# Hybrid eight-layer kernel: attention rewritten from one head at a time to four heads in two passes

## The chip, the cores and the metric

One core of one Trainium2 chip runs the whole program. The metric is the device time of one execution in microseconds, the median of several runs.

## The reference, cut to what matters

Eight layers follow each other on x of 4 sequences x 256 tokens x 256 features, each as x + layer(LN(x)): a time mix, a mixture of 8 experts, a state-space layer, a mixture of 8, grouped attention (ATTA), a mixture of 32 experts with top 4 (MOE1), grouped attention with ALiBi slopes (ATTB), and a second mixture of 32. The change is in the two attention layers:

```python
q = (x @ Wq).reshape(b, n, NUM_KV_GROUPS, GROUP_SIZE, HEAD_DIM)   # 4 groups x 4 heads x 16
k = (x @ Wk).reshape(b, n, NUM_KV_GROUPS, HEAD_DIM)
v = (x @ Wv).reshape(b, n, NUM_KV_GROUPS, HEAD_DIM)
scale = 1.0 / np.sqrt(HEAD_DIM).astype(np.float32)
scores = jnp.einsum('bqgsd,bkgd->bgsqk', q, k) * scale
# later keys masked, softmax over keys, times v, @ Wo + bo
```

All of it is fp32. ATTB adds slope x (key - query) to a score and takes head i with key group i % 4, where ATTA takes i // 4.

## The kernel before, in words

The program is written out by hand for each engine. Each engine runs its own list in order, and semaphores tie the lists together. PSUM is eight banks of 128 x 512 fp32. `claim` (a wait until the bank's last reader is done) and `filled` (a wait until a matmul group is complete) are on nearly every path.

**Stacks.** fp32 scores come from bf16 matmuls. `split` (DVE for sequence 0 of a layer, POOL for the others) takes q and k apart into three bf16 parts, SP writes the parts to HBM (`q_parts`, `k_parts`) and reads them back six times each, so that 96 rows of `Qs` and `Ks` hold the six products of parts that matter: one bf16 matmul with 96 rows in depth is a score in nearly fp32. ATTB has six more rows with the slopes. There are two buffers of each, and all of these DMAs stand in SP's list in the function `stack`.

**Main loop, 64 heads a layer.** For head j: `scores(j + 2)` makes 128 x 128 scores (first queries, first keys) and 128 x 256 (second queries, all keys), each with a matmul that adds the mask (L700 to L703). `maxima` on DVE takes the two row maxima (L1424, L1425). `exps` on ACT takes the exponentials (L1059, L1060). `turn(j)` transposes three squares on PE in fp32 (L711). `high` on ACT and `low` on DVE take the result apart into two fp16 parts (L1068, L1430). `values(j - 2)` multiplies by three bf16 parts of v, 15 matmuls of 17 columns (L729); the 17th column is the row sum. `context` on DVE divides (L1442, L1445).

**Work between heads.** `between` places, by the tables `NEXT` and `LAST`, the pieces of other sequences: LN transposes (L434), keys (L660), queries (L672) and values (L667) of the sequence two ahead, the transposes of the context and the output projection (L683) of the one behind. All of these use bank 0. The first two sequences of ATTA are begun inside the mixture before it, MOE0B, on PE after tiles 5 and 7 (`START`), those of ATTB after MOE1's blocks. MOE0B's expert matmuls are L497; DVE combines them (L1289 to L1295). The last four tiles of MOE1 are combined (L1594) inside ATTB's first sequence, by the table `COMBINE`.

```python
scores(0)
scores(1)
for j in range(B * HEADS):
    if j + 2 < B * HEADS:
        scores(j + 2)
    turn(j)
    if j >= 2:
        values(j - 2)
    between(j // HEADS, j % HEADS, work)
```

## Time and profile before

| what | value |
|---|---|
| median of 3 runs | 1016.36 us (1013.39 to 1016.45) |
| the profiled execution | 1014.78 us |
| its span | 1013.0 us |
| granted TensorE clock, mean | 0.835 of 2.4 GHz |
| instructions | 18673 |
| PE, DVE, ACT, POOL busy | 784.5, 602.6, 362.2, 345.2 us |

Times in all views count from the first instruction of the profiled execution. A matmul's busy time includes the way through its pipeline, so for the rate of a chain of matmuls the difference of two starts is read, not the duration. An fp32 matmul stands in the trace as two records, an fp32 transpose as one. PEclk 1.00 is 2.4 GHz, 0.50 is 1.2 GHz.

### The profile page before, as it was taken

How to read it: one execution, taken by the hardware profiler on the slowest of the kernel's cores; microseconds unless marked ns; L12 is line 12 of the kernel's file. 1: busy time of each engine (PE TensorE's matmuls, PEld its weight loads, DVE VectorE, ACT ScalarE, POOL GpSimd, SP SyncE). 2: the span in 40 equal slices, each digit the busy share in tenths (PEclk: the TensorE clock that was granted, in tenths of full speed). 3: DMA queues.
4: the chain of work that ended last, by engine and by line, in shares of the span. 5: the costliest groups of instructions: out<-in, count | busy, mean ns of one | idle time of the engine just before them, and what ended most of it. 6: DMA issues, size and time to landing. Idle time of an engine off the chain costs nothing.

```text
span 1013.0 us, 18673 instructions
## 1 busy us (share of the span) xinstructions
PE 784.5 (77%) x5662; PEld 581.7 (57%) x5662; DVE 602.6 (59%) x1729; ACT 362.2 (36%) x1090; POOL 345.2 (34%) x484
## 2 busy tenths in 40 slices
PE   3478999988778988989865999827789864999900
PEld 2355446666555444878753887505678752887600
DVE  6994664866554545777856444343887856444332
ACT  2211002652212000767731554302667731554300
POOL 4311002044320012422006665276522006665264
PEclk9775997979887988889965999955889965999955
DMA  8000000000006504434001668736433001568843
GB/s 321 2 1 1 1 1 0 1 1 1 1 1 249 125 0 63 73 49 61 23 22 30 176 182 150 131 94 127 76 49 61 23 22 31 164 187 149 129 115 102
DMA packets 60074, 75.79 MB, mean 75 GB/s; under 512 B 8528, under 2 KB 52568, under 8 KB 59364
## 3 DMA queue, kind: packets, MB, share of 16 engines
q1 hardware_dynamic: 50768, 49.46, 18.7%
q0 software_dynamic: 9216, 25.18, 13.0%
q8 instruction: 51, 0.84, 0.4%
q14 instruction: 39, 0.32, 0.1%
HBM read 50.75 MB, written 23.86 MB: 74 GB/s over the span
## 4 chain that ended last, share of the span: by engine, by line
PE 53%; DVE 21%; DMA 8%; issue 7%; ACT 5%; POOL 4%; SPq 1%; DVEq 0%; POOLq 0%; ACTq 0%
PE bank L497 11%; PE bank L837 7%; DMA late<-normed_x,tok 5%; PE bank L850 4%; PE bank L820 3%; POOL early L1744 2%; PE bank L545 2%; PE bank L711 2%; PE bank L582 2%; PE bank L683 2%; DMA early<-grouped_y,slot 2%; PE bank L672 2%; PE bank L729 2%; ACT late L1068 2%; DVE early L1533 2%
## 5 line engine op out<-in xcount | busy, mean ns | idle before, releaser
L1731 POOL DMA_INDIRECT late<-normed_x,tok x128 | 121.4, 948 | 76.1 <-PE bank L820 68.4
L1629 POOL TENSOR_TENSOR rstd<-ve,neghalf 128x2 f32<-128x2 f32 (+1 forms) x27 | 20.6, 762 | 329.9 <-DVE ve L1159 329.8
L497 PE MATMUL bank<-early,xT 128*128 128x512 f32 x256 | 118.8, 618 | 0.0
L837 PE MATMUL bank<-arena,late 128*128 x512 | 112.6, 344 | 0.4
L1561 DVE TENSOR_TENSOR late<-late,bank 128x96 f32<-128x96 f32 x128 | 32.6, 254 | 125.0 <-ACT late L1118 125.0
L877 ACT ACTIVATE xT<-bank 128x256 f32<-128x256 f32 x64 | 24.5, 390 | 214.5 <-PE bank L434 214.1
L837 PEld LDWEIGHTS bank<-arena,late 128*128 128x128 f32 x512 | 82.5, 194 | 9.9 <-issue 7.8
L1430 DVE TENSOR_TENSOR late<-bank,late 128x384 f16<-128x384 f32 x128 | 71.2, 556 | 25.9 <-ACT late L1068 25.5
L1112 ACT ACTIVATE late<-bank 128x256 f32<-128x256 f32 x128 | 49.2, 384 | 103.4 <-PE bank L820 103.4
L497 PEld LDWEIGHTS bank<-early,xT 128*128 128x128 f32 x256 | 49.4, 198 | 60.2 <-issue 52.2
L711 PE MATMUL bank<-mats,late 128*128 128x128 f32 x384 | 71.7, 300 | 11.7 <-ACT late L1060 11.3
L729 PE MATMUL bank<-vt,late 128*128 128x17 bf16 x1920 | 68.5, 172 | 15.4 <-DVE late L1445 14.8
L729 PEld LDWEIGHTS bank<-vt,late 128*128 128x128 f16 x1920 | 68.2, 98 | 19.1 <-issue 16.1
L1744 POOL DMA_INDIRECT early<-grouped_y,slot x64 | 61.1, 955 | 46.4 <-DMA grouped_y<-late 27.9
L850 PE MATMUL bank<-arena,late 96*128 x256 | 76.7, 382 | 0.0
L434 PE MATMUL bank<-mats,xn 128*128 128x128 f32 x128 | 32.3, 365 | 55.7 <-DVE xn L1164 42.0
L1068 ACT ACTIVATE late<-bank 128x384 f16<-128x384 f32 x128 | 63.8, 498 | 24.0 <-PE bank L711 23.5
L820 PE MATMUL bank<-mats,late 128*128 128x128 f32 x256 | 52.7, 288 | 12.4 <-DMA late<-normed_x,tok 11.9
L1060 ACT ACTIVATE late<-bank,nmax 128x256 f32<-128x256 f32 x128 | 61.1, 477 | 0.0
L1594 DVE SCALAR_TENSOR_TENSOR X<-early,wts,X 128x256 f32<-128x256 f32 x64 | 32.0, 500 | 46.7 <-DMA early<-grouped_y,slot 45.1
L1289 DVE SCALAR_TENSOR_TENSOR acc<-bank,cmb,acc 128x256 f32<-128x256 f32 x96 | 41.6, 479 | 29.0 <-PE bank L497 28.8
L1566 DVE COPY late<-bank 128x256 f32<-128x256 f32 x128 | 54.4, 425 | 2.9 <-PE bank L850 1.4
(238 smaller groups left out, 1670.8 us busy)
## 6 DMA issues: line engine op xcount, KB each, us to landing
grouped_y<-late SPq DMA_DIRECT2D x128, 128.0 KB, 3.0
arena<-in_gu_w SPq DMA_DIRECT2D x1, 6144.0 KB, 19.1
early<-q_parts SPq DMA_DIRECT2D x48, 128.0 KB, 5.3
arena<-in_dn_w SPq DMA_DIRECT2D x1, 3072.0 KB, 32.5
q_parts<-late SPq DMA_DIRECT2D x16, 192.0 KB, 2.1
early<-in_f_w SPq DMA_DIRECT2D x1, 2048.0 KB
normed_x<-xn SPq DMA_DIRECT2D x16, 128.0 KB, 1.8
late<-normed_x,tok POOLq DMA_INDIRECT x128, 3.7
```

What stands on the lines that cost most here:

```text
L497: ins = mm(p[:, :], xcols(t)[:, c, :], f0_w[:, c, pair * 512:(pair + 1) * 512], start=(c == 0), stop=(c == DC - 1))
L711: ins = nc.tensor.transpose(p[:, c * P:(c + 1) * P], pexp[:, n % 3, c * P:(c + 1) * P], ident)
L729: ins = mm(bank[bk][:, lo:lo + VW], w[:, n % 3, c * P:(c + 1) * P], vt[:, seq % 3, l, h * NG + g, :], start=(k == 0), stop=(k == len(todo) ...
L820: ins = nc.tensor.transpose(bank[k][:, i * P:(i + 1) * P], xb[:, c % 4, i * P:(i + 1) * P], ident)
L837: ins = mm(bank[2 + k][:, 0:2 * FI], xbT[:, k, i, :], gu_w[:, i, bass.ds(e, 2 * FI)], start=(i == 0), stop=(i == DC - 1))
L850: mm(bank[6 + k][:, 0:D], hT[:, k, :], dn_w[:, bass.ds(e, D)], start=True, stop=True).then_inc(s["down"], 1)
L1060: nc.scalar.activation(pexp[:, n % 3, P:3 * P], p[:, P:3 * P], ACT.Exp, bias=nmax[:, n % 4, 1:2]).then_inc(as_["exp"], 1)
L1068: nc.scalar.activation(p_hi[:, n % 3, :], filled_bank(("turn", n))[:, 0:3 * P], ACT.Copy).then_inc(as_["hi"], 1)
L1430: V.tensor_tensor(p_lo[:, n % 3, :], filled_bank(("turn", n))[:, 0:3 * P], p_hi[:, n % 3, :], ALU.subtract).then_inc(as_["lo"], 1)
L1566: V.tensor_copy(yb[:, c % NXB, :], bank[6 + k][:, 0:D]).then_inc(s["yb"], 1)
L1731: G.indirect_dma_start(out=xb[:, j % NXB, :], out_offset=None, in_=xn_d[:], in_offset=bass.IndirectOffsetOnAxis(ap=tok[:, j:j + 1], axis=0 ...
L1744: G.indirect_dma_start(out=yg[:, i % NYG, :], out_offset=None, in_=yg_d[:], in_offset=bass.IndirectOffsetOnAxis(ap=slot[:, i:i + 1], axis= ...
```

## The change

Per step, four heads that share a key group ("a group"; 16 groups a layer) are done at once, in two passes.

- **Pass 1, `peak`**: in three fills of a bank (first queries x first keys, second queries x first keys in a bank fill of its own, second queries x second keys), 128 x 128 scores of four heads, queries on partitions. Their maxima (`maxima`, three reductions of 128 x 512 on DVE) are made into two bf16 rows, transposed (`turn_peaks`), copied by ACT and written by two small DMAs of SP (`peaks`) into two more rows of `Qs`.
- **Pass 2, `score`**: the same products with keys on partitions, with the maximum subtracted by the two rows. ACT takes exp of 128 x 512 straight into fp32 tiles (`pT0`, `pT1`). Nothing is transposed or taken apart after it.
- **`values`**: four fp32 matmuls a group, v as the stationary operand with 32 columns (16 of v, 16 of ones), moving operands of 512, 512, 256 and 256 columns, output on partitions 32 x (0 to 3) of one bank. `unload` (ACT), `turn_out` (PE) and `context` (DVE) turn and divide the result, two groups at a time. Wo's rows are reordered to fit. v is no longer taken apart.
- **Stacks**: three buffers in place of two; key stacks of sequences 2 and 3 go out on POOL's queue; SP's list has the small `peaks` DMAs between its query stacks.
- **Order of the loops in the diff**: PE's main loop, then DVE's, then SP's.
- **Starts**: `START` begins ATTA's first sequences after MOE0B's tiles 3 to 6; DVE splits sequence 0 after tile 5 (was 6). Work uses two banks in turn.

```diff
-        START = {5: 0, 7: 1}
+        START = {3: (0, (1,)), 4: (0, (2, 3)), 5: (1, (1,)), 6: (1, (2, 3))}
...
-        COMBINE = {0: 4, 1: 5, 12: 6, 14: 7}
+        COMBINE = {0: (4, 5), 3: (6, 7)}
...
+                def peak(i, f):
...
+                    if f != 1:
+                        mm(p[:, :].rearrange("p (x k) -> p x k", k=P), ident_b[:, :],
+                           mask_b[:, :].unsqueeze(1).to_broadcast([P, NS, P]), start=True, stop=False)
+                    for x, i_ in enumerate(hs_):
+                        ins = mm(p[:, x * P:(x + 1) * P], q_[0:K1, i_, queries], k_[:, keys],
+                                 start=(f == 1), stop=(f == 1 or x == NS - 1))
...
+                def score(i, f):
+                    if f == 0:
+                        pe.wait_ge(nm_in[n % 2], 16 * MAXROWS * (n // 2 + 1))
...
+                def values(i):
...
+                    to = [p[(2 * (g % 2) + x) * VW:(2 * (g % 2) + x + 1) * VW, :] for x in range(2)]
+                    for x in range(2):
+                        mm(to[x], vt[:, seq % 3, g, :], pT0[:, n % 2, 2 * x:2 * x + 2, :], start=True, stop=False)
+                    for x in range(2):
+                        ins = mm(to[x].rearrange("p (i q) -> p i q", q=T)[:, :, P:T], vt[:, seq % 3, NG + g, :],
+                                 pT1[:, n % 2, 2 * x:2 * x + 2, :], start=False, stop=True)
...
+                for i in range(GROUPS):
+                    if i + 1 < GROUPS:
+                        turn_peaks(i + 1)
+                    for f in range(FILLS):
+                        if i + 2 < GROUPS:
+                            peak(i + 2, f)
+                        score(i, f)
+                    if i >= 1:
+                        values(i - 1)
+                    between(i // NG, i % NG, work)
...
+                for i in range(GROUPS):
+                    b, g = i // NG, i % NG
+                    if b + AHEAD_SEQ < B and g == 1:
+                        ln_norm(layer, pair(b + AHEAD_SEQ))
+                    if i + 2 < GROUPS:
+                        maxima(i + 2)
+                    if layer == ATTB and i in COMBINE:
+                        for t in COMBINE[i]:
+                            combine(MOE1, t)
+                    between(b, g, work)
...
+                for b in range(AHEAD_SEQ):
+                    seq = r * B + b
+                    out_keys(sp, nc.sync, seq)
+                    for c in range(DC):
+                        out_queries(seq, c)
+                    stacked_keys(sp, nc.sync, layer, seq)
+                    stacked_queries(seq)
+                for i in range(GROUPS):
+                    peaks(i)
+                    b, g = i // NG, i % NG
+                    nxt = r * B + b + AHEAD_SEQ
+                    if b + AHEAD_SEQ < B and g == 3:
+                        for c in range(DC):
+                            out_queries(nxt, c)
+                    if 1 <= b and b - 1 + AHEAD_SEQ < B and g == 0:
+                        stacked_queries(nxt - 1)
```

PE, one head of the main loop of ATTA before (`bank<-early` is a score out of the stacks, `mats,late` the transposes of the exponentials, `vt,late` the products with v):

```order
L700 MATMUL bank<-early 128x128
L701 MATMUL bank<-mask_b,ident_b 128x128
L702 MATMUL bank<-early 128x256
L703 MATMUL bank<-mask_b,ident_b 128x128
L711 MATMUL bank<-mats,late 128x128 x3
L729 MATMUL bank<-vt,late 128x17 x15
```

And one group of four heads in the changed kernel, with bank numbers (L787 `turn_peaks`, L773 and L776 `peak`, L799 to L806 `score`):

```order
L787 MATMUL bank5<-ident_b,nm_b 8x128 x2
L773 MATMUL bank1<-mask_b,ident_b 128x512
L776 MATMUL bank1<-early 128x128 x4
L799 MATMUL bank3<-early 128x512
L801 MATMUL bank3<-ident_b,mask_b 128x2x128
L776 MATMUL bank2<-early 128x128 x4
L799 MATMUL bank4<-early 128x512
L801 MATMUL bank4<-ident_b,mask_b 128x2x128
L773 MATMUL bank1<-mask_b,ident_b 128x512
L776 MATMUL bank1<-early 128x128 x4
L804 MATMUL bank3<-early 128x512
L806 MATMUL bank3<-ident_b,mask_b 128x512
```

This is ATTA's group 0, for which `values` does not run yet; in every later group its two rows, L822 and L824 with two matmuls each, come next. Four times 22 matmuls and transposes have become 26, with the fp32 transposes gone and wide fp32 products in place of narrow bf16 ones.

SP's list in ATTB before, the last sequence's stacks and what follows them (`early<-q_parts` is one read of the query stack, `normed_x` belongs to the layer after):

```order
L1819 DMA k_parts<-late 64x3x256
L1822 DMA q_parts<-late 128x3x256 x2
L1830 DMA early<-k_parts 16x4x256 x6
L1833 DMA early<-q_parts 16x16x256 x6
L1845 DMA normed_x<-xn 128x256 x8
```

And in the changed kernel, from sequence 1 of ATTB on:

```order
L455 DMA k_parts<-late 64x3x256
L1949 DMA q_parts<-late 128x3x256 x2
L482 DMA early<-in_al_q 6x4096
L484 DMA early<-in_al_k 8x1024
L472 DMA early<-k_parts 16x4x256 x6
L1956 DMA early<-q_parts 16x16x256 x6
L1964 DMA early<-nmT 1x4x256 x8
L1949 DMA q_parts<-late 128x3x256 x2
L1964 DMA early<-nmT 1x4x256 x2
L1956 DMA early<-q_parts 16x16x256 x6
```

The rows of maxima (`early<-nmT`, two a group) stand behind both sequences' stacks, and again behind the query parts and the query stack of each later sequence.

## Rows read from the trace of the kernel before

**Rows 1.** The page: its head
```profile
span 1013.0 us, 18673 instructions
```
**Rows 2.** Windows: stretch, its length, busy (x instructions) by engine, clock, DMA share, GB/s
```profile
406.17:515.00 108.83, 97.06 (x1516) 85.57 (x1516) 83.86 (x243) 76.93 (x217) 23.43 (x46) 0.90 0.29 48
702.64:819.00 116.36, 98.34 (x1516) 86.38 (x1516) 91.73 (x259) 78.59 (x218) 32.66 (x54) 0.87 0.30 51
```
**Rows 3.** Chain of waits around ATTA: start, length, what
```profile
353.03 7.06 PE bank L497 x16
...
374.68 2.09 PE bank L672 x4
...
399.12 7.00 DMA early<-q_parts
406.17 0.29 PE bank L700
```
**Rows 4.** Timeline of one head in ATTA, 484 us on: start, length, engine, line
```profile
484.23 0.22 PE L701 MATMUL bank<-mask_b,ident_b 128*128 128x128 bf16 x1
...
484.24 0.28 DVE L1424 TENSOR_REDUCE nmax<-bank 128x1 f32<-128x128 f32 x1
...
484.29 0.27 PE L702 MATMUL bank<-early 96*128 96x256 bf16 x1
...
484.40 0.22 PE L703 MATMUL bank<-mask_b,ident_b 128*128 128x128 bf16 x1
484.43 0.41 DVE L1425 TENSOR_REDUCE nmax<-bank 128x1 f32<-128x256 f32 x1
...
484.77 0.56 DVE L1430 TENSOR_TENSOR late<-bank,late 128x384 f16<-128x384 f32 x1
484.82 0.53 PE L729 MATMUL bank<-vt,late 128*128 128x17 bf16 x15
484.88 0.37 ACT L1059 ACTIVATE late<-bank,nmax 128x128 f32<-128x128 f32 x1
485.15 0.47 ACT L1060 ACTIVATE late<-bank,nmax 128x256 f32<-128x256 f32 x1
...
485.51 0.49 ACT L1068 ACTIVATE late<-bank 128x384 f16<-128x384 f32 x1
```
**Rows 5.** Weight load beside fp32 matmuls, and four N=256 fp32 records at full clock
```profile
388.68 0.19 PEld L497 LDWEIGHTS bank<-early,xT 128*128 128x128 f32 x1 [0.24 <-issue]
...
452.96 0.96 PE bank L672 x4
```
**Rows 6.** End of MOE0B on DVE; the first sequence after MOE1 on PE
```profile
398.14 0.42 DVE L1295 TENSOR_TENSOR X<-acc 128x256 f32<-128x256 f32 x1
...
681.39 2.07 PE L672 MATMUL bank<-xT,at_q 128*128 128x256 f32 x4 [0.47 <-ACT late L1033]
```
**Rows 7.** SP's queue at ATTB's start
```profile
700.75 2.89 SPq L1822 DMA_DIRECT2D q_parts<-late  x2
703.74 2.78 SPq L1830 DMA_DIRECT2D early<-k_parts  x6
706.57 2.88 SPq L1833 DMA_DIRECT2D early<-q_parts  x6
```
**Rows 8.** DMA issues: queue, count, size, median us from issue to landing
```profile
q_parts<-late SPq DMA_DIRECT2D x16, 192.0 KB, 2.1
...
early<-k_parts SPq DMA_DIRECT2D x48, 32.0 KB, 1.9
```
**Rows 9.** Windows, columns as in rows 2: a stall, and the DMA load of a query stack
```profile
434.00:436.00 2.00, 0.43 (x5) 0.19 (x3) 1.89 (x6) 1.85 (x6) 0.04 (x1) 0.95 0.12 29
436.00:438.00 2.00, 1.11 (x21) 1.08 (x22) 1.15 (x3) 0.07 (x1) 0.00 (x0) 0.50 0.35 100
...
444.00:446.00 2.00, 2.00 (x30) 1.78 (x28) 1.51 (x4) 1.86 (x7) 0.00 (x0) 1.00 0.00 0
...
712.00:714.00 2.00, 0.05 (x1) 0.05 (x1) 1.90 (x7) 0.84 (x3) 0.00 (x0) 0.57 1.12 96
```

More of the change, by code:

```diff
@@ L525, in moe0 @@
                     if t in START and attention_next(layer):
-                        attention(layer + 1, start=START[t])
+                        attention(layer + 1, *START[t])
             def mamba():
@@ new lines, in peak @@
+                    if g == 0 and f == 0:
+                        pe.wait_ge(*keys_in(seq))
+                        pe.wait_ge(*queries_in(seq))
+                        if b < SETS:
+                            pe.wait_ge(w_in[f"rows{set_of(seq)}"], 16 if layer == ATTA else 48)
+                    q_, k_, hs_ = Qs[set_of(seq)], Ks[set_of(seq)][0:K1, g, :], heads_of(layer, g)
+                    bk = P1_BANKS[(FILLS * n + f) % 2]
+                    p = claim(pe, bk, ("peak", FILLS * n + f), (as_["nmax"], FILLS * n + f + 1))
@@ L734, in attention @@
                 if start is not None:
-                    for i in sorted(NEXT):
-                        work(NEXT[i][0], start, NEXT[i][1])
+                    for g in parts:
+                        for name, h in NEXT[g]:
+                            work(name, start, h)
                     return
-                scores(0)
-                scores(1)
-                for j in range(B * HEADS):
-                    if j + 2 < B * HEADS:
-                        scores(j + 2)
-                    turn(j)
-                    if j >= 2:
-                        values(j - 2)
-                    between(j // HEADS, j % HEADS, work)
-                    if j // HEADS == B - 1 and j % HEADS in TURN_NEXT and moe_next(layer):
-                        ln_T(layer + 1, TURN_NEXT[j % HEADS], 0)
@@ L754, in moe1 @@
+                values(GROUPS - 1)
+                for name, h in FINAL:
+                    work(name, B - 1, h)
             def moe1(layer):
@@ L1018, in mamba, with attention, work @@
                             xT_copy(layer + 1, k)
-            def attention(layer, start=None):
+            def attention(layer, start=None, parts=sorted(NEXT)):
                 r = (layer - ATTA) // 2
-                def work(name, b, h, bk=0):
+                def work(name, b, h):
                     t = b * HALVES + h
@@ L1070, in attention, with unload @@
+                def unload(b, h):
+                    seq = r * B + b
+                    k = HALVES * seq + h
+                    act.wait_ge(*filled(("av", NG * seq + 2 * h + 1)))
+                    if k >= 1:
+                        act.wait_ge(*filled(("out", k - 1)))
+                    nc.scalar.activation(cu, filled_bank(("av", NG * seq + 2 * h + 1))[:, :], ACT.Copy).then_inc(as_["cu"], 1)
                 if start is not None:
-                    for i in sorted(NEXT):
-                        work(NEXT[i][0], start, NEXT[i][1])
+                    for g in parts:
+                        for name, h in NEXT[g]:
+                            work(name, start, h)
@@ L1073, in attention @@
                     return
-                exps(0)
-                for j in range(B * HEADS):
-                    if j + 1 < B * HEADS:
-                        exps(j + 1)
-                    high(j)
-                    between(j // HEADS, j % HEADS, work)
-                    if j // HEADS == B - 1 and j % HEADS in TURN_NEXT and moe_next(layer):
-                        xT_copy(layer + 1, TURN_NEXT[j % HEADS])
-                for name, h, bk in FINAL:
-                    work(name, B - 1, h, bk)
+                peaks_turned(0)
@@ new lines, in attention @@
+                for i in range(GROUPS):
+                    b, g = i // NG, i % NG
+                    if i + 1 < GROUPS:
+                        peaks_turned(i + 1)
+                    exps(i)
+                    between(b, g, work)
+                    if b == B - 1 and moe_next(layer):
+                        for t in TURN_EARLY.get(g, ()):
+                            xT_copy(layer + 1, t)
+                    if g == 0 and b >= 1:
+                        unload(b - 1, 1)
+                    if g == 2:
+                        unload(b, 0)
@@ L1085, in moe1 @@
+                unload(B - 1, 1)
+                for name, h in FINAL:
+                    work(name, B - 1, h)
             def moe1(layer):
```

496 lines of the change are left out of this document (284 added, 212 removed).

## Prediction

> **What bounds the kernel now.** I read the windows first. ATTA runs from 406.2 to 515.0 us, ATTB from 702.6 to 819.0: 108.8 and 116.4 us out of a span of 1013.0 [rows 1, 2], and all the rest is left almost as it is. In both PE is busy for some 85 to 90%, DVE and ACT for 68 to 79% by sums in which one instruction overlaps the next. The timeline of one head then gives the rates: on ACT 0.27 us from start to start after 128 columns and 0.36 after 256; on DVE 0.19 after 128 and 0.34 after 256; one head came about every 1.0 to 1.3 us, with all three engines nearly full [rows 4]. The chain of waits shows what starts ATTA: MOE0B's last two tiles, one sequence's work between them, then 7.0 us until the query stack has landed [rows 3]. Last, a stall at 434 us: PE 0.43 of 2 us busy, the granted clock 1.2 GHz in the next window and 2.4 GHz again by 444 [rows 9].
>
> **PE per group of four heads, at 2.4 GHz.** N=128 in bf16 takes 0.06 us, N=256 0.11 [rows 4], so N=512 0.22. Pass 1: 2 x 0.22 + 12 x 0.06 = 1.16. Pass 2: 4 x 0.22 + 2 x 0.11 = 1.10. Turning the maxima 0.12. Then values. An fp32 matmul is two records of 7.06/16 = 0.44 at N=512 [rows 3] and 0.96/4 = 0.24 at N=256 [rows 5]; four matmuls one after another are 4 x 0.44 + 4 x 0.24 = 2.72. Here they go in turn to different output partitions, 32 array columns each. No row shows whether two such matmuls run at once, so the ends are 2.72 (never) and 1.36 (always two). If only matmuls on the same columns wait for each other and the start order is kept, the second record of the first runs beside the first record of the second, and the four need 3 x 0.44 + 2 x 0.24 = 1.80. I take 1.80: the nearest row of two instructions at once is the weight load, 0.19 of it wholly beside a matmul whose weights it doesn't touch [rows 5]. So a group is 4.18, or 5.10 if values are serial. Before, four heads needed 4 x (0.29 for scores and masks, some 0.33 for three transposes, 0.53 for 15 matmuls of values [rows 4]) = about 4.6: PE gains little, and loses if serial.
>
> The Trainium skill (TensorEngine Tiling (Array Packing), Key Properties) says that tiles of the array run in parallel, and TensorE: Matmul & The Clock Gate, in its part on packing small matmuls, gives 2.38 times for three column tiles. By that values would cost near 1.8; no run here shows it yet.
>
> **DVE and ACT per group.** DVE: three reductions of 512, by the slope 0.19 + 3 x 0.15 = 0.64 each, and three tiny operations of some 0.2: 2.5, against 4 x (0.19 + 0.34 + 0.56) = 4.4. ACT: three exps of 0.27 + 3 x 0.09 = 0.54, the copy of the maxima 0.35, half an unload 0.3: 2.3, against 4 x 1.0. Both fall behind PE, which becomes the bound. v's splitting goes: on POOL it was hidden, on DVE it stood ahead of the LN of the next sequence at ATTB's start (below).
>
> **The loop of a layer.** 16 x 4.18 less the peaks of two groups, done before it (2.3): 64.6. Beside it PE has, inside the loop, the work for two new sequences, each 4 transposes of half a 0.24 record, keys and two queries of 0.96 [rows 5] and values of about the same: 8.6 in all; for the three sequences behind, transposes and projections, 10.1; the next layer's transposes 0.9. Loop: 84.2 (serial values: 98.9).
>
> **The start of ATTA.** The sequences' work moves ahead and alternates two banks, so that the three waits for ACT's copies within a sequence go, and with them the drop to 1.2 GHz, at which queries took 2.09 in place of 0.96 [rows 3, 5]; one such wait, 0.47, stands in [rows 6]. From 353.0: tiles 4 to 7 are 4 x 7.7, two transposing steps 1.0, two sequences 2 x 3.9: PE is free at 392.6, not 406.2. But DVE still combines tile 7, which ended at 398.6, 3.7 after PE's last expert [rows 6]: 396.3 now; then maxima 2.6, turn and copy 0.7, two DMA issues 0.6, and the landing of a small DMA, bounded by the 1.9 of a key stack and the 2.1 of a larger one [rows 8]. First score at about 402, 4 earlier than before; the stacks have landed by then.
>
> **The start of ATTB.** First scores came at 702.6 [rows 2]. The alternation saves about 1 and v's missing split about 2: PE's first peaks at some 699.7, and SP's queue moves up as much. But SP issues the first maxima only behind the stacks of sequence 1: query parts out by 703.6 - 3 = 700.6 [rows 7], the constant rows and the key stack 2.8 + 0.7, the query stack issued from some 704.5. In the trace that stack was issued at 706.6 [rows 7] and the DMA engines were still full until about 713.5, seven later [rows 9]. So the first maxima land at 711.5, and the first score is at 711.8, 9 later than now. Queued behind the waiting score on PE is the third group's peak, on DVE its maxima, and behind these the combines of MOE1's tiles 4 and 5 that the next sequence needs: +3, an estimate between 0 and the 7.6 by which ATTB, with the same combines, is longer than ATTA now [rows 2].
>
> **Stalls and the tail.** Twice a layer SP waits for query parts and sends 6 x 128 KB before the next maxima. Parts take 2.1 to land [rows 8] and the stack 7 (above), against a group of 4.2: two maxima per late sequence come some 2 late, two such sequences a layer, and the clock may fall each time. I take 8 a layer, between 0 and 20.  After each start PE has been idle: 6 us at half clock, +3. Tail: unload, turn, divide, turn, copy, project, add: 0.7 + 0.6 + 1.1 + 1.1 + 0.4 + 2.4 + 0.5 = 6.8.
>
> **The sum.** ATTA ends at 402 + 84.2 + 3 + 8 + 6.8 = 504.0, 11.0 earlier. ATTB in today's times ends at 711.8 + 84.2 + 3 + 3 + 8 + 6.8 = 816.8, 2.2 earlier. That is -13 on an execution of 1014.8, whose median stands at 1016.4, 1.6 above it: about 1002.
>
> **Rivals.** (1) Column groups don't run at once. Then the loop is 98.9, stalls 4, since PE asks later: ATTA 514.7 (-0.3), ATTB 827.5 (+8.5), in all +8: 1023, slower. For it: no row shows two matmuls at once. It decides above some 2.3 us for the values of a group, where the sum reaches zero. (2) Maxima behind the stacks. If every stall costs the clock too, as at 434 [rows 9], 20 a layer in place of 8: +24, so 1026. For it: SP's list, and a PE that is less busy now than before; against it: maxima are made one group ahead, 4.2 us, and need some 3.3. (3) Better than summed: stalls hidden (0 a layer) and values near 1.4 (-7 a layer): -16 -14, so 972 to 985. For it: DVE and ACT have 40% of slack, which fills gaps that today's loop can't. (4) The change of START does nothing, because DVE's combine of tile 7 ends ATTA's start anyway: 1002 + 4, within the range.
>
> **Chances.** The forecast 0.44, rival 1 0.25, rival 2 0.13, rival 3 0.11, the places between that end near nothing 0.07. The range holds the forecast, rival 1 with a few us above it, most of rival 2 and the near part of rival 3: 978 to 1031. Two executions of this kernel can't be told apart within 0.3%. Faster 0.56 (the forecast, rival 3 and a little of the rest), same 0.09, slower 0.35.
>
> **What would show it.** Values: the four matmuls of a group (eight records) take 1.8 us from first to last at 2.4 GHz if right, 2.7 if rival 1 is. ATTA's first score at 402, ATTB's some 12 us after its first peak. ATTA 102 long from its first score to its end. PE the engine with the least slack, DVE and ACT under 70%. Few windows at 1.2 GHz within the loops; were there ten or more us of them per layer, rival 2 holds. It is wrong as a whole if a group takes PE over 5 us without stalls, or if ACT or DVE wait less than PE.

## The result and the profile after

The changed kernel takes 1042.63 us (median of 4 runs, 1039.27 to 1048.49) where the kernel before took 1014.88 beside it on the same chip (1012.43 to 1016.45). The ratio is 1.0282, with a 95% interval from 1.0229 to 1.0335: **slower by 2.8%**. The forecast was 1002 us, which is faster, with a range of 978 to 1031; the result lies outside it.

The page of the changed kernel, its span and the busy time of the engines:

```profile
span 1041.4 us, 14421 instructions
...
PE 784.1 (75%) x3870; PEld 508.5 (49%) x3870; DVE 552.6 (53%) x1546; ACT 298.3 (29%) x850; POOL 344.7 (33%) x475
```

Some 4,250 instructions are gone, DVE has 50 us and ACT 64 us less to do than before, and PE is busy as long. The two layers are longer nevertheless. Windows of the changed kernel: each layer from its first peak to its first score, and from there to its end (us, then busy us and records of PE, PEld (the weight loads), DVE, ACT and POOL, granted clock, DMA share, GB/s):

```profile
392.40:405.90 13.50, 5.35 (x37) 2.83 (x35) 6.52 (x16) 0.74 (x2) 0.00 (x0) 0.60 0.70 94
405.90:524.91 119.01, 99.29 (x583) 49.36 (x584) 55.42 (x143) 44.42 (x94) 22.20 (x38) 0.89 0.21 31
709.97:724.28 14.31, 6.62 (x37) 3.49 (x38) 5.66 (x13) 0.75 (x2) 0.28 (x1) 0.50 0.69 103
724.28:847.33 123.05, 97.38 (x586) 48.12 (x586) 62.87 (x159) 45.42 (x96) 30.33 (x47) 0.89 0.24 39
```

Against [rows 2]: ATTA was 108.8 us from its first score to its end with 97.1 of them busy on PE; it is 119.0 with 99.3 busy. ATTB was 116.4 with 98.3; it is 123.1 with 97.4. The next table takes these lengths apart, both kernels counted to the end of a layer's last addition (some 0.4 us behind the ends in [rows 2]). "Waits" are PE's idle times of the timeline, "half clock" is an estimate, half of PE's busy time in the stretches at 1.2 GHz, and "rest" is what is left, PE's work at full clock:

| layer | us | waits | half clock | rest |
|---|---|---|---|---|
| ATTA before | 109.2 | 11.3 | 10.4 | 87.5 |
| ATTA changed | 119.0 | 19.4 | 12.5 | 87.1 |
| ATTB before | 116.8 | 17.2 | 12.5 | 87.1 |
| ATTB changed | 123.1 | 25.5 | 10.4 | 87.2 |

So PE's work is what it was, the half clock was there before too, and what has grown is the waiting, by 8 us a layer. Ahead of each first score there is now also a stretch in which PE is mostly idle. DVE is busy for 47% of ATTA, and yet PE waits for it. What PE waits for, over the whole execution (releaser: us in total, times, longest); L799 is a group's first score, L773 a fill of peaks that begins with the mask, L787 the turning of the maxima:

```profile
PE bank L799 <- DMA early<-nmT: 21.0, 6, 4.3
PE bank L773 <- DVE nm L1549: 16.4, 12, 4.7
...
PE bank L787 <- DVE nm_b L1556: 7.2, 7, 1.4
...
PE bank L773 <- DMA early<-q_parts: 3.6, 1, 3.6
PE bank L787 <- DVE late L1569: 3.5, 1, 3.5
```

The chain that ended last holds the first kind six times, once at the start of each layer and twice a layer where a late sequence's query stack is sent (start us, us, what):

```profile
400.27 5.58 DMA early<-nmT
...
437.36 6.49 DMA early<-nmT
...
472.23 6.03 DMA early<-nmT
...
718.76 5.47 DMA early<-nmT
...
762.10 7.34 DMA early<-nmT
...
796.55 5.53 DMA early<-nmT
```

Two rows of maxima, 2 KB each, take 5.5 to 7.3 us to arrive. The second kind of wait has this look. Timeline of DVE, POOL and PE at 427 us (start us, us, engine, line, operation, idle time before it):

```profile
427.94 0.64 DVE L428 CAST late<-late 128x256 bf16<-128x256 f32 x1
428.50 0.40 POOL L428 CAST late<-late 128x256 bf16<-128x256 f32 x1
428.62 0.55 DVE L429 TENSOR_TENSOR late<-late 128x256 bf16<-128x256 f32 x1
428.97 0.72 POOL L429 TENSOR_TENSOR late<-late 128x256 bf16<-128x256 f32 x1
429.09 0.68 DVE L1549 TENSOR_REDUCE nm<-bank 128x4 f32<-128x512 f32 x1
429.69 0.67 DVE L1549 TENSOR_REDUCE nm_far<-bank 128x4 f32<-128x512 f32 x1
...
429.83 0.39 PE L773 MATMUL bank<-mask_b,ident_b 128*128 128x512 bf16 x1 [1.85 <-DVE nm L1549]
```

DVE splits a late sequence's second query half and the reductions stand behind it in its list. The third fill of a group needs the bank that the first of these reductions frees, so PE waits 1.85 us. The clock falls at every start and around some of these waits, not all: it is at 1.2 GHz behind those that end at 443.9 us (4.34 long) and 463.5 (1.85), and stays at 2.4 GHz behind those that end at 429.8 (1.85) and 478.3 (2.72). Windows of PE, 2 us each (busy us, granted clock, DMA share, GB/s):

```profile
396.00:398.00 2.00, 1.77 (x11) 0.50 0.17 47
...
416.00:418.00 2.00, 2.00 (x9) 0.50 0.00 0
418.00:420.00 2.00, 1.86 (x14) 0.72 0.00 0
420.00:422.00 2.00, 2.00 (x19) 1.00 0.04 10
...
430.00:432.00 2.00, 2.00 (x15) 1.00 0.59 143
...
442.00:444.00 2.00, 0.10 (x1) 0.75 0.05 4
444.00:446.00 2.00, 2.00 (x9) 0.50 0.00 0
```

From about 395 to 419 us, 443 to 450, 464 to 467 and 522 to 525 PE runs at 1.2 GHz: 27 us of these lie behind ATTA's first score, and with the waits in them taken out they lengthen PE's work by some 12 us.

### The profile page after: what moved, and what is told of

It is laid out like the page before. It is cut to its first block, busy times and chain, and to the rows that moved or that the text cites. A ratio compares the mean times of both kernels' runs of the same rounds, so it can differ in the third digit from the quotient of the medians.

```text
span 1041.4 us, 14421 instructions
## 1 busy us (share of the span) xinstructions
PE 784.1 (75%) x3870; PEld 508.5 (49%) x3870; DVE 552.6 (53%) x1546; ACT 298.3 (29%) x850; POOL 344.7 (33%) x475
## 3 DMA queue, kind: packets, MB, share of 16 engines
q0 software_dynamic: 10272, 26.43, 13.8%
## 4 chain that ended last, share of the span: by engine, by line
PE 52%; DVE 19%; DMA 13%; issue 5%; POOL 5%; SPq 4%; ACT 2%; DVEq 0%; POOLq 0%; ACTq 0%
PE bank L562 10%; PE bank L938 7%; DMA late<-normed_x,tok 5%; PE bank L951 4%; DMA early<-nmT 4%; PE bank L822 3%; PE bank L921 3%; POOL early L1878 2%; PE bank L610 2%; DMA early<-grouped_y,slot 2%; PE bank L647 2%; PE bank L756 2%; SPq L1956 2%; DVE early L1658 2%; DVE st L1274 1%
## 5 line engine op out<-in xcount | busy, mean ns | idle before, releaser
L1171 ACT ACTIVATE late<-bank 128x512 f32<-128x512 f32 x96 | 54.5, 598 | 65.7 <-PE bank L806 32.7
L1549 DVE TENSOR_REDUCE nm<-bank 128x4 f32<-128x512 f32 x64 | 44.2, 690 | 51.6 <-PE bank L776 49.2
L921 PE MATMUL bank<-mats,late 128*128 128x128 f32 x256 | 52.7, 288 | 12.8 <-DMA late<-normed_x,tok 12.2
L499 PEld LDWEIGHTS bank<-mats,xn 128*128 128x128 f32 x128 | 18.8, 183 | 67.9 <-DVE xn L1284 40.9
L921 PEld LDWEIGHTS bank<-mats,late 128*128 128x128 f32 x256 | 33.8, 145 | 36.0 <-DMA late<-normed_x,tok 25.8
L1238 ACT ACTIVATE late<-bank 128x96 f32<-128x96 f32 x128 | 32.0, 250 | 47.7 <-PE bank L938 47.7
L773 PE MATMUL bank<-mask_b,ident_b 128*128 128x512 bf16 x64 | 28.9, 451 | 20.0 <-DVE nm L1549 16.4
## 6 DMA issues: line engine op xcount, KB each, us to landing
arena<-in_gu_w SPq DMA_DIRECT2D x1, 6144.0 KB, 19.4
```

The costliest lines, as they stand in the source:

```text
L499: ins = nc.tensor.transpose(p[:, c * P:(c + 1) * P], xn[:, t, c * P:(c + 1) * P], ident)
L921: ins = nc.tensor.transpose(bank[k][:, i * P:(i + 1) * P], xb[:, c % 4, i * P:(i + 1) * P], ident)
L1171: nc.scalar.activation(to, filled_bank(("score", FILLS * n + f))[:, :].rearrange("p (x q) -> p x q", q=P if f == 2 else T), ACT.Exp).then_ ...
L1549: V.tensor_reduce(to, filled_bank(("peak", FILLS * n + f))[:, :].rearrange("p (x k) -> p x k", k=P), AX_X, ALU.max, negate=True).then_inc( ...
```

## The experiments

All times are medians of 4 runs (10 for e18) beside runs of the kernel before (medians from 1010.3 to 1012.5); the changed kernel stands at ratio 1.0282, and runs are compared by their ratios. The two parts of a layer's length are read from each profiled execution: from the first matmul of a peak on the stacks (L776, in ATTB 0.4 us behind the mask with which the window above begins) to the first score, and from there to the end. With the same code ahead of it, ATTA's first peak came between 387 and 393 us in these executions, so lengths are compared, not ends.

| run | us | ratio [95%] | ATTA | ATTB |
|---|---|---|---|---|
| the change | 1042.6 | 1.0282 [1.0229, 1.0335] | 13.5 + 119.0 | 13.9 + 123.0 |
| e1 first rows first | 1034.0 | 1.0219 [1.0148, 1.0290] | 9.5 + 119.8 | 9.7 + 125.0 |
| e2 late queries on POOL | 1033.8 | 1.0242 [1.0168, 1.0316] | 13.0 + 114.8 | 14.3 + 125.7 |
| e3 no wait for rows | 1021.8 | 1.0112 [1.0057, 1.0168] | 9.5 + 110.2 | 9.7 + 119.5 |
| e4 one pass | 944.6 | 0.9355 [0.9303, 0.9407] | 0 + 84.9 | 0 + 89.5 |
| e5 same columns in turn | 1038.4 | 1.0249 [1.0213, 1.0284] | 12.3 + 118.6 | 13.8 + 124.4 |
| e6 split on POOL | 1040.9 | 1.0265 [1.0233, 1.0297] | 12.3 + 118.7 | 14.3 + 126.1 |
| e7 START as before | 1048.5 | 1.0345 [1.0297, 1.0394] | 12.4 + 118.6 | 13.8 + 125.1 |
| e8 busy until first score | 1034.1 | 1.0256 [1.0181, 1.0331] | 11.7 + 115.4 | 13.3 + 122.5 |
| e9 pass 1 unread | 987.6 | 0.9744 [0.9716, 0.9772] | 2.4 + 104.1 | 4.2 + 103.3 |
| e11 before, no maxima | 996.1 | 0.9865 [0.9816, 0.9914] | 102.1 | 108.1 |
| e12 combines first | 1032.1 | 1.0182 [1.0149, 1.0216] | 13.1 + 120.0 | 13.5 + 116.9 |
| e13 = e1 + e2 + e12 | 1029.4 | 1.0175 [1.0119, 1.0232] | 9.5 + 116.4 | 9.7 + 123.6 |
| e14 values one after another | 1063.3 | 1.0525 [1.0475, 1.0575] | 13.0 + 131.2 | 13.5 + 138.8 |
| e15 one pass, four banks | 926.6 | 0.9161 [0.9132, 0.9190] | 0 + 77.6 | 0 + 79.9 |
| e16 = e15, START as before | 938.9 | 0.9275 [0.9234, 0.9317] | 0 + 80.4 | 0 + 81.8 |
| e17 = e13 + e8 | 1026.6 | 1.0145 [1.0092, 1.0199] | 11.6 + 109.0 | 13.2 + 119.4 |
| e18 = e17, half of each peak read | 1016.4 | 1.0058 [1.0032, 1.0083] | 10.8 + 109.7 | 12.3 + 114.1 |
| e19 = e17 + e6 | 1026.8 | 1.0154 [1.0119, 1.0188] | 11.6 + 114.9 | 13.0 + 116.5 |

**The rows on SP's queue (e1, e2, e3).** In e1 SP sends the maxima of the first two groups ahead of sequence 1's stacks:

```diff
                     for c in range(DC):
                         out_queries(seq, c)
+                    if b == 1:
+                        peaks(0)
+                        peaks(1)
                     stacked_keys(sp, nc.sync, layer, seq)
```

> Edit: at the start of each attention layer SP sends the maxima rows of groups 0 and 1 before the key and query stacks of sequence 1, not behind them; nothing else. Theory A (rows queue behind stacks): the first score comes 3 to 5 us earlier in ATTA (405.9 now) and 6 to 9 us earlier in ATTB, in all 8 to 14 us less than the changed kernel's 1042.6, so 1029 to 1035. Theory B (the loop is bound by its own chain of maxima, DVE and clock, and a late start is absorbed, because sequence 1's stacks then come later and group 4's peak waits for them): within 4 us of 1042.6.

In e2 the query parts and stacks of sequences 2 and 3 go to POOL's queue, where their key stacks are:

```diff
                         out_keys(pool, G, r * B + nxt)
+                        for c in range(DC):
+                            out_queries(pool, G, r * B + nxt, c)
                         stacked_keys(pool, G, layer, r * B + nxt)
+                        stacked_queries(pool, G, layer, r * B + nxt)
```

> Edit: query parts and query stacks of sequences 2 and 3 go out on POOL's queue, so that SP's queue holds only maxima rows in the loop. Theory A, queue order: PE's waits for rows of 2.7 and 4.3 us in the loop go, and with them some of the 1.2 GHz stretches: 8 to 16 us less, 1027 to 1035. Theory A', the DMA engines are full whoever issues: the waits stay at 2 to 4 us each and the time stays within 4 us of 1042.6. Theory B: also within 4 us, but with the waits gone and others (DVE maxima) in their place.

In e3 the rows are made but never sent, and pass 2 subtracts no maximum:

```diff
-                    if f == 0:
-                        pe.wait_ge(nm_in[n % 2], 16 * MAXROWS * (n // 2 + 1))
-                    k_ = Ks[set_of(seq)][0:K2, g, :]
+                    k_ = Ks[set_of(seq)][0:K1, g, :]
...
-                    peaks(i)
```

> Edit: the maxima are still made, turned and copied, but no row is sent by DMA, pass 2 does not wait for any, and does not subtract a maximum (the softmax is the same in exact arithmetic). Theory A: all waits for rows go, 9 to 12 us per layer with the start, and the clock drops behind them: 25 to 35 us less, 1008 to 1018, about the kernel before. Theory B: PE then waits for DVE's reductions and ACT's exponentials instead: only 5 to 12 us less, 1030 to 1038.

e1 takes 4 us from each start and nothing from the loops; for ATTB 6 to 9 had been expected. In e2 the waits for rows inside ATTA's loop fall from 7.1 us to 1.3, and ATTA from 119.0 to 114.8; ATTB doesn't get shorter, since its waits for DVE grow. By the medians neither is told apart from the change (the intervals overlap); the traces show what they do. e3, where nothing waits for rows, is 1.7% below the change, between its two theories: some 17 us are the rows' DMA. The Trainium skill (DMA: Bandwidth & Descriptors, Queues, rings and completion order) says that a DMA engine takes one queue's descriptors in order and goes round between the queues; e2 agrees: the late query stacks are still 6 x 128 KB, but sent on another queue they hold the rows up for 1.3 us in ATTA's loop in place of 7.1.

**Pass 1 (e4, e9, e11, e15).** e4 leaves pass 1 out on all engines; no maximum is subtracted. e9 keeps the peaks' matmuls on PE, with nobody to read them (no reductions, no turning, no rows). e11 is the kernel before with a constant 4 subtracted in place of the row maxima. e15 is e4 with the scores on four banks:

```diff
-        P1_BANKS, P2_BANKS, WORK_BANKS = (1, 2), (3, 4), (0, 5)
+        P1_BANKS, P2_BANKS, WORK_BANKS = (1, 2), (3, 4, 1, 2), (0, 5)
...
-                    bk = P2_BANKS[(FILLS * n + f) % 2]
+                    bk = P2_BANKS[(FILLS * n + f) % 4]
```

> Edit: pass 1 is left out altogether, with maxima, turning and rows; scores are computed once, with keys on partitions, without subtracting a maximum. It takes 1.28 us of PE and 2.5 us of DVE from each of 32 groups beside the waits. Theory A: 1.28 x 32 = 41 us less than e3, so 970 to 980. Theory B (maxima chain is the bound): more than that below the changed kernel in one step, 60 to 75 us, so 968 to 982, with e3 giving little of it.

> Pass 1 stays on PE with all its matmuls, but nothing reads it: DVE's reductions, the turning of the maxima, ACT's copy and the DMA of the rows are left out, and pass 2 subtracts no maximum. It splits the 77 us between the run without the rows' DMA (1021.8) and the run without pass 1 (944.6). Theory (waits for DVE's reductions, and the clock that falls behind them, are most of it): PE's share is 32 x 1.16 = 37 us, less what of it fills the waits for ACT's exponentials (some 15 us in the run without pass 1): 965 to 982. Rival (it is PE's own work, larger than summed from starts): over 1000.

> The kernel before, without its row maxima: DVE's two reductions a head are left out and the exponentials subtract a constant 4 in place of the maximum. It is what the run without pass 1 (944.6) has to be held against. Theory (before, a head takes 1.0 to 1.3 us because PE, ACT and DVE are all nearly full, so that taking 0.53 us a head from DVE leaves PE and ACT as bounds): 128 x 0 to 0.15 us, 993 to 1012. Rival (the maxima stand in the chain from scores to exponentials, and the three score banks make that chain the bound): 25 to 45 us faster, 965 to 990.

> Without pass 1 (left out altogether; no maximum is subtracted), and the scores go round four PSUM banks, the two of the peaks among them, not two. Theory (in the run without pass 1 PE waited 16.4 us, 29 times, for ACT's exponential to free a score bank): those waits go, PE then bounds at some 2.8 us a group against ACT's 2.3: 10 to 16 us faster than 944.6, 928 to 935. Rival (ACT is by then the bound, so the wait moves to the values' wait for the exponentials): 940 to 947.

e4 went far below what either theory allowed, 77 us under e3. e9, which came out a little above its theory's range, splits that, by the ratios. Between e9 and e4 lie 39 us, the price of the peaks' matmuls (37 by the prediction's 1.16 a group; the waits are others in the two runs, so the match is rough). The 37 us between e3 and e9 are the turning on PE, some 7 by the 0.2 us a group between starts in the timeline, and what comes from DVE's reductions: waiting for them and half clock. Of this the sum had only 3 us, for ATTB's combines. With the 17 of e3 that makes some 47 us of waiting and half clock for a maximum; in the kernel before, the maxima cost 14 (e11). In e4 PE still waited for ACT to free a score bank:

```profile
PE bank L807 <- ACT late L1163: 16.4, 29, 1.6
```

and e15, with no such wait left, takes 18 to 20 us less, a little more than expected. It beats both kernels, by 8.4% the one before, and e11 by 7%. It subtracts no maximum: with these inputs the exponentials stay in range, which a kernel for other inputs could not rely on.

**Array columns (e5, e14).** e5 changes only the order of a group's four values matmuls; e14 also writes both halves to the same 32 output partitions (one half's results are lost):

```diff
-                    to = [p[(2 * (g % 2) + x) * VW:(2 * (g % 2) + x + 1) * VW, :] for x in range(2)]
+                    to = [p[2 * (g % 2) * VW:(2 * (g % 2) + 1) * VW, :] for x in range(2)]
...
                         mm(to[x], vt[:, seq % 3, g, :], pT0[:, n % 2, 2 * x:2 * x + 2, :], start=True, stop=False)
-                    for x in range(2):
```

> Values of a group in another order: both matmuls on the first 32 array columns, then both on the next 32, in place of one and one in turn. Theory (column groups run at once when they alternate; values were measured at 1.41 us a group): an fp32 matmul of two records has to wait for the one before it on its own columns, so x=0 N=512, x=0 N=256 now run one after another and only the second pair can overlap the tail of the first. Serial 4 records of 0.22 to 0.44 give up to 2.72 a group; if neighbours still overlap, some 1.8 to 2.0. 32 groups x 0.4 to 1.3 us: 13 to 40 us longer than the change, 1055 to 1080. Rival (the overlap comes from somewhere else, each record of an fp32 matmul on M=32 is simply short): no difference, 1042 within 4.

> Both halves of a group's values are written to the same 32 output partitions, one accumulation after the other, so that they use the same array columns (the second half's results are lost). It prices the first rival of the prediction. Theory (matmuls on different columns overlap, on the same they don't): eight records one after another, 4 x 0.44 + 4 x 0.22 = 2.7 us a group against the 1.41 measured: 32 x 1.3 = 42, of which 0 to 15 vanish in waits that PE has anyway: 1063 to 1085. Rival (the records overlap whatever their columns): 1036 to 1045.

A group's values at 2.4 GHz, first in the change, then in e14:

```profile
421.92 1.05 PE L822 MATMUL bank<-late,vt 128*32 128x512 f32 x4
422.81 0.60 PE L824 MATMUL bank<-late,vt 128*32 128x256 f32 x4
423.34 1.08 PE L726 MATMUL bank<-xT,at_k 128*64 128x256 f32 x4
```

```profile
482.30 1.04 PE L822 MATMUL bank<-late,vt 128*32 128x512 f32 x2
483.18 0.59 PE L823 MATMUL bank<-late,vt 128*32 128x256 f32 x2
483.61 1.02 PE L822 MATMUL bank<-late,vt 128*32 128x512 f32 x2
484.47 0.59 PE L823 MATMUL bank<-late,vt 128*32 128x256 f32 x2
485.00 0.66 PE L746 MATMUL bank<-mats,late 128*128 128x128 f32 x4
```

From the first start to the next other matmul it is 1.42 us against 2.70, the prediction's two ends (1.36 and 2.72). So on different columns two run at once throughout, on the same columns they follow each other. (Columns and output partitions go together in this kernel; no run separates them.) That costs 2.4% over the change, 25 us, rather than 32 x 1.28 = 41: the rest disappears in waits. e5's order made no difference, against its first theory. Its trace shows how:

```profile
479.74 1.06 PE L822 MATMUL bank<-late,vt 128*32 128x512 f32 x4
480.62 0.61 PE L823 MATMUL bank<-late,vt 128*32 128x256 f32 x4
```

**The clock after the start (e8).** PE runs 32 matmuls of 512 columns into a free bank ahead of each layer's first score, which nothing reads:

```diff
+                        if f > 0:
+                            warm(4)
...
+                        if i == 0 and f == 0:
+                            warm(16)
                         score(i, f)
```

> Between the peaks of the first three groups of each layer PE runs 32 matmuls of 512 columns that nothing reads (4 after each second and third fill of the first two groups, 16 ahead of the first score), so that it is not idle while the reductions and the rows' DMA go on. Theory (the half clock from 395 to 419 and from 712 to about 733 comes from PE's idleness at the start): with PE busy the clock stays at 2.4 GHz, and of the 13 us at half clock after each first score half, 6 or 7, is saved, less 0 to 2 for matmuls that stand in the way: 8 to 13 us faster than the change, 1028 to 1033. Rival (the clock falls all the same, and the added matmuls delay the first groups): 1041 to 1050.

Windows of e8's ATTA, columns as above:

```profile
389.31:401.28 11.97, 10.62 (x71) 5.04 (x70) 6.78 (x16) 0.74 (x2) 0.00 (x0) 1.00 0.79 112
401.28:516.69 115.41, 93.32 (x587) 47.48 (x586) 54.24 (x143) 44.19 (x95) 22.20 (x38) 0.94 0.22 32
```

PE is busy for 10.6 of 12.0 us and the clock stays at 2.4 GHz, where its mean was 0.60 of that in the change. The loop has 6.0 us less of busy PE and 2.6 more of waiting: part of the saved time goes to waits for the rows (1.3 more) and for DVE (0.9 more). ATTB's first peak still comes at 1.2 GHz; it gains 1 us. By the ratios the gain (0.3%) is not separated from nothing.

**DVE's other work in front of the reductions (e6, e12).** e6 moves the late split from DVE to POOL; e12 combines MOE1's tiles 4 and 5 before the third group's maxima:

```diff
                 maxima(0)
                 maxima(1)
+                if layer == ATTB:
+                    for t in COMBINE[0]:
+                        combine(MOE1, t)
```

> The second half of the query split of sequences 2 and 3 goes from DVE back to POOL. Theory (DVE late with the maxima gates PE's peak banks): the waits of 1.85 us at 429.8 and 463.5 in ATTA and 752.0 and 787.8 in ATTB, each right after that split, go, and with the later one of each layer the 3.5 us at half clock: 2 x (3.7 + 1.7) = 11, less what POOL's longer split makes the query stack late (0 to 3 a layer): 5 to 11 us faster than the change, 1032 to 1037. Rival (the query stack is what matters: POOL's split ends later, the stack lands later, and the rows of maxima behind it on SP's queue are later by as much): no gain or slower, 1042 to 1050.

> DVE combines MOE1's tiles 4 and 5 ahead of the third group's maxima in ATTB, where DVE stood idle for 4.5 us before the first score, and not behind them. Theory (the combines delay the maxima of the fourth group, 4.74 us of PE idle at 736, at half clock, and 3.51 at 759): both waits shrink by the 4.4 us that the combines take, and full clock may come back earlier: 4 to 9 us faster than the change, 1034 to 1039. Rival (the gathered rows of tiles 4 and 5 have not landed by then, so DVE waits with the third group's maxima behind it): 1042 to 1047.

Of the edits that keep pass 1 whole, rows included, e12 is the one that is separated from the change alone: 1.0% below it, ATTB's loop 6.1 us shorter. It shows that DVE's combines ahead of the reductions cost time. e6 gains nothing, as its rival had it: PE's waits for the reductions fall from 16.4 to 9.0 us and those for the rows rise from 21.0 to 27.6.

**START (e7, e16).** The table START is put back, with DVE's first split after tile 6:

```diff
-        START = {3: (0, (1,)), 4: (0, (2, 3)), 5: (1, (1,)), 6: (1, (2, 3))}
+        START = {5: (0, (1, 2, 3)), 7: (1, (1, 2, 3))}
```

> The changed kernel with START as before: both sequences of ATTA begun inside MOE0B after tiles 5 and 7, and DVE's split of the first one after tile 6. Theory (the earlier start brought PE's first peak forward by about what was summed, 13 us): ATTA's first peak is some 8 to 12 us after MOE0B's last expert again, ATTA's end moves as much, and nothing of it is lost later: 1041 plus 7 to 12, 1048 to 1053. Rival (rival 4 of the prediction: DVE's combine of tile 7 and the rows of maxima set the first score, so START does nothing): 1038 to 1045.

> The run without pass 1 and with four score banks, with START as before. Theory (with no maxima to wait for, PE can begin scores as soon as the stack is there, so the whole 8 to 12 us of the earlier start are seen): 8 to 13 us slower than the run with four banks. Rival (as in the changed kernel, whatever that shows, because the stacks of the first sequence set the start): within 3 us of it.

In e7 PE's first peak comes at 400.3 us in place of 387 to 393, and the first score at 412.7 where the change and e5 have 405.9 and 399.9. The median is 6 us above the change, inside overlapping intervals; on the one-pass kernel the same edit costs 12 us, clearly. So START works. In the prediction it was worth some 4 us, since DVE's combine was to hold the first score; on the changed kernel its worth isn't separated from that.

**Together (e13, e17, e18, e19).** e13 has e1, e2 and e12; e17 adds the matmuls of e8; e18 lets the reductions read 64 of each 128 keys (so the shift is the maximum over half the keys); e19 adds e6 to e17.

> Three edits together, all with pass 1 kept: the first two groups' rows ahead of sequence 1's stacks on SP's queue, query parts and stacks of sequences 2 and 3 on POOL's queue, MOE1's tiles 4 and 5 combined ahead of the third group's maxima. One by one they gave 0.6, 0.4 and 1.0% against the change. Theory (three separate waits, so the gains add): 2.0% in all, 1.008 of before, 1017 to 1024. Rival (they shorten the same chain, DVE's reductions stay the limit behind each): 1026 to 1033.

> The three edits of the run at 1.0175 of before and the matmuls that nothing reads ahead of the first score, pass 1 kept. Theory (the three edits stopped adding up because the half clock after each start, some 20 us a layer there, remained): at full clock 20 us of half clock give 8 or 9 a layer, less 2 for matmuls in the way: 12 to 16 us faster than 1029, so 1013 to 1018, near the kernel before. Rival (DVE's reductions, not the clock, set the pace once rows and queries are out of the way): 1024 to 1031.

```diff
-                        V.tensor_reduce(to, filled_bank(...)[:, :].rearrange("p (x k) -> p x k", k=P), AX_X,
+                        V.tensor_reduce(to, filled_bank(...)[:, :].rearrange("p (x k) -> p x k", k=P)[:, :, 0:P // 2], AX_X,
```

> On top of the three edits and the matmuls that nothing reads: DVE's reductions read 64 of each 128 keys, so the shift is the maximum over half the keys only; PE's matmuls are all there. A reduction should take 0.69 - 256 x 1.2 ns = some 0.4 us in place of 0.69. Theory R (the rate of the reductions sets PE's pace in pass 1): 96 reductions x 0.3 = 28 us less DVE time; more than 12 us of it show, against the run at 1.0145 of before: below 1014. Theory B (DVE's bursts of other work, splits and combines, in front of the reductions are what PE waits for, in six places): 2 to 8 us, 1018 to 1024.

> On top of the three edits and the matmuls that nothing reads: the second half of the query split of sequences 2 and 3 on POOL. Alone it gave nothing, since the rows' DMA waits rose from 21 to 28 us; with query stacks off SP's queue that can't happen. Theory B (DVE's bursts): the four waits of 1.86 us (424.7, 454.4, 730.4, 766.9 in the run at 1.0145) go, 4 x 1.86 = 7.4 and the half clock behind some of them: 6 to 11 us faster, 1015 to 1020. Theory R (rate of the reductions) or late stacks: within 3 us of 1026.

e13 is no better than e12 alone, and e17 is within its interval: the rivals held both times. What the unread matmuls do is seen in ATTA's loop, which has 7 us at 1.2 GHz in e17 and 24 in e13, and is 7.4 us shorter, of which 2.2 are lost again ahead of the first score. In e13 ATTB's loop is as long as in the change (123.6): it begins 4 us earlier, at half clock, and runs into DVE's combines of tiles 6 and 7 (3.98 us at 756.9, 3.50 at 745.3). e18's result, 9 us below e17, lies between its two theories: DVE is busy 26 us less with reductions, but PE's waits for them are 17.3 us against 17.6. e19 came out as its second theory had it, at e17's time. The split is off DVE, and in ATTA this stands in its place (DVE, then POOL ahead of it, then PE):

```profile
432.34 3.34 POOL L489 DMA_DIRECT2D early<-q_parts  x6
435.70 1.41 POOL L1788 TENSOR_TENSOR X<-X,rows 128x256 f32<-128x256 f32 x2
437.06 0.73 POOL L1783 TENSOR_TENSOR rstd<-ve,neghalf 128x2 f32<-128x2 f32 x1
437.83 0.74 DVE L1313 TENSOR_SCALAR xn<-X,mv,rstd 128x256 f32<-128x256 f32 x2 [6.94 <-POOL rstd L1783]
...
439.22 0.61 PE L790 MATMUL bank<-mask_b,ident_b 128*128 128x512 bf16 x1 [7.60 <-DVE nm L1578]
```

POOL issues the query stack with the next LN's power behind it, DVE waits for the power with the reductions behind that, and PE waits for the reductions: 7.6 us in one place, for the two of 1.86 that went, and ATTA's loop is 5.9 us longer than in e17. In ATTB's loop PE's waits for the reductions do fall, from 9.6 to 6.1 us, and it is 2.9 us shorter.

## Why the prediction was wrong, step by step

**Right in sum, partly by luck: PE's work.** A group without stalls takes 4.1 us (forecast 4.18). But values take 1.42, the lower end, where 1.80 was taken; the turning takes 0.24 and not 0.12, and the two passes 2.43 and not 2.26. The errors go against each other. The near 1.8 that the prediction had from a figure for three column tiles doesn't hold for two either: they are 1.90 times as fast at once as one after another (2.70 to 1.42). At full clock ATTA's PE work is near 88 us (99.3 x 0.89), against 84.2 and a tail of which some 4 is work. Rival 1 is excluded, and e14 confirms its price: 25 us, where 21 were forecast.

**Right: the earlier start of PE.** First peak at 392.4 us (392.6 forecast) in ATTA; that it fits to 0.2 us is luck, as it came between 387 and 393 in kernels with the same code ahead. In ATTB it came at 710.0, 700.1 without the 9.9 by which MOE1's combines ahead of it are later (699.7 forecast). Rival 4 doesn't hold: e7's first score is 7 to 13 us later, and e16 costs 12 us.

**Too small: the rows' landing.** It was taken at about 2 us from [rows 8]. In ATTA the rows stand behind sequence 1's query stack: ACT has copied the maxima by 396.9, SP issues the rows from 399.5, and they take 5.6. The first score came at 405.9 in place of 402, although DVE's combine of tile 7, which was to end at 396.3, ended at 393.5. For ATTB the prediction had seen that queue; the first score still came 2.6 late, at 714.4 in the old kernel's time. e1 proves it: 4 us less between first peak and first score in both layers.

**The step that failed: stalls, 8 a layer plus 3 of half clock.** These terms had little more in them than the rows behind late stacks. Measured in ATTA: 19.4 us of waiting, 1.9 of it in the tail that was summed apart, and some 12 of half clock: 29 in place of 11, hence 119.0 in place of 102; in ATTB 25.5 and about 10, for 123.0 in place of 105. By the prediction's own sign, ten or more us at 1.2 GHz in a layer's loop, rival 2 (20 a layer) was the one, and it was still too small. Of the 44.9 us of waiting in both loops 13.1 are for rows, 19.1 for the maxima and what stands around them on DVE, and 12.7 for the rest, ACT's copies and LN among it.

The trace of the kernel before could have warned of it. It had 11.3 and 17.2 us of waits in these two loops, and the loops ran at 1.2 GHz for 23 and 30 us. Its longest waits of PE there:

```profile
PE bank L729 <- DVE late L1445: 14.8, 6, 2.5
PE bank L711 <- ACT late L1060: 11.3, 13, 2.2
```

L1445 is `context`, a piece of DVE's other work for which PE stood still up to 2.5 us at a time. The sum had 91.0 us of PE work and tail for the new loop, no less than the 87.5 of the old one; its gain in the loops lay in taking waits and half clock together from 21.7 and 29.7 us to 11 and 14, and no row stood behind that.

**DVE's bursts** are what no rival had. From DVE's busy share (under 70% forecast, 47% measured) it was concluded that DVE has slack. But three fills of peaks go round two banks and each needs a reduction of 0.69 us before the next but one, so PE can't be more than two fills ahead of DVE. A split (2.3 us up to the first reduction), LN or combine of up to 4.4 us in DVE's list then stops PE, as at 429.8 us above, and after some of these waits PE runs at half clock. Before, a head's reductions were 0.53 us [rows 4] and scores went round three banks. e12 shows the bursts' part for one pair of combines, 1.0%; e9 gives the size of all that hangs on the reductions, bursts or not: 37 us with the turning.

The errors add up: in ATTA 3.9 (start) and 17 (loop), in ATTB 2.6 and 18: some 42 us, and the forecast of -13 became +28.

**What stays open.** How much of the 37 us between e3 and e9 is waiting and how much half clock isn't separated, nor how much comes from the bursts and how much from the pace of the reductions: e18 takes only from the pace and e19 only moves a burst, and neither settles it. No run gives the peaks a third bank, which would test the two-bank bound directly. Of e18's gain the traces show 0.9 us at each start and 5.3 in ATTB's loop, at a clock of 0.96 in place of 0.91, with waits as long as before; why the clock held there is open. No tried version that keeps pass 1's reductions, e18 among them, is faster than the kernel before.

## What to carry to other kernels

Read the waits and the half clock of the stage in the old trace first, and ask of each what the change does to it; a sum that lets them shrink needs a reason. A busy share tells nothing of how far one engine can run ahead of another: count the buffers between them, turn them into microseconds, and compare that with the longest burst in the list of the engine that frees them. A second pass whose result must go through PSUM, DVE, PE, ACT and a DMA before the first can go on costs its matmuls (39 us here, and some 7 for the turning) and as much again in waits and half clock (some 47), so leave the value out, bound it, or keep it on the engine that has it. And several small edits to a chain of waits don't add: what is moved off one queue (e6, e13, e19) stands in another's way.

## What the runs showed of the hardware

- **Matmuls on different array columns pass one another.** In e5 the kernel has 512, 256 columns on the first 32 array columns and then 512, 256 on the next; the trace has both of 512 from 479.74 and both of 256 from 480.62, as if the order were the old one, in 1.42 us. The Trainium skill (TensorEngine Tiling (Array Packing), Key Properties) has tiles that work independently of each other; this trace agrees, and goes as far as the second pair not waiting for what stands ahead of it in the kernel's text. Whether the engine lets it pass or the list had that order before it reached the engine, the trace doesn't tell.
- **DVE is slower beside POOL.** A cast of 128x256 on DVE (L428) takes 0.29 us at 377.67, with POOL idle, and 0.64 at 427.94, where POOL is at the same work on the keys; so it does in all four such places. The Trainium skill (SBUF — State Buffer, SBUF: two separate sides) says that the two share a pair of ports, which one of them holds for a whole instruction when DVE runs in a two-port mode or reads two inputs from SBUF. The trace agrees in that DVE's time doubles; POOL's own cast takes 0.40 us beside DVE's (428.50) and alone (385.89).
- **2 KB behind 768 KB.** A row of maxima issued right behind a query stack of 6 x 128 KB lands after 5.5 to 7.3 us; with the first rows issued ahead of it, in e1, PE doesn't wait for them at either start.
- **Work that nobody reads can hold the clock.** 32 unread matmuls kept 2.4 GHz through ATTA's start, which had run at 1.2 GHz for 24 us; in ATTB, where the first peak came at 1.2 GHz, the clock rose 5 us later and fell again 9 us behind the first score.
